# A graph and expert network on one core: dummy matmul counts without waits, a residual sum without its wait, and the router's mean as products of one column

## The chip, the core and the metric

One core of a Trainium2 chip. The kernel is one program with an order written out by hand for each engine (TensorE = PE, VectorE = DVE, ScalarE = ACT, GpSimd = POOL, SyncE = SP for DMAs) and with semaphores between them. The metric is the device time of one execution in microseconds, the median of several runs.

## The reference, cut to what matters

Four layers work on x, 128 nodes by 768 features in float32. In each, a graph step and a feed-forward step follow a layer norm and are added to x:

```python
x = x + L0_gnn(_layernorm(x), ...)      # attention over the graph, 8 heads and a second layer
x = x + L0_ffn(_layernorm(x)[None], ...)[0]
x = x + L1_gnn(_layernorm(x), ...)
...
x = x + L3_gnn(_layernorm(x), ...)
x = x + L3_ffn(_layernorm(x)[None], ...)[0]
```

The last step holds a small router, of which the change touches the second layer:

```python
e = _gelu(_ln(x, r_ln_g, r_ln_b) @ r_in_w.T + r_in_b)          # 128 x 512
g = jnp.mean(e[:, RESERVE:, :], axis=1, keepdims=True)         # one row of 512, the mean over nodes 1 to 127
f = jnp.concatenate([e, jnp.broadcast_to(g, e.shape)], axis=-1)
h1 = _gelu(f @ r_o1_w.T + r_o1_b)                              # 128 x 1024 by 1024 x 512
```

## The kernel before, in words

All weights come through a ring of eight slots that SyncE fills ahead. A stage's product takes xT, the transposed rows in six chunks of 128 features, as stationary operand and streams the weights (`product`, line 1339). The router, q and k use `product_T` (line 1682): the weights are stationary in blocks of 128x128 and the transposed activations stream 128 columns, so that the result is transposed already. Each float32 matmul shows as two records in the trace.

Between two stages lies a seam. VectorE adds the product to x in two parts (`add_residual`, 864), takes statistics of each part (673), then mean and variance. For a `normalise` (687) POOL computes the inverse root (`inverse_root`, 363), and VectorE writes the normalised rows xn in two halves of 384 columns (691). A `centre` (694) needs no root at once. TensorE then transposes or aggregates xn chunk by chunk: chunks 0 to 2 wait for the first half, 3 to 5 for the second (`in_halves`, 1328), ScalarE and VectorE copy the results to xT, and the next product starts.

While TensorE has nothing to do in a seam it runs dummies: `stay_warm(n)` (1286) issues n bfloat16 matmuls of 128x512 into a spare bank of PSUM. `warm_until(n, name, value)` (1292) issues n of them and then waits for a semaphore, mostly the variance or the inverse root. The dummies behind that wait so run only when VectorE or POOL has come that far. There are eight seams with dummies from the second stage on, plus one before comb is transposed (1527) and one between the router's transposes and its first product (1702).

POOL also computes `residual_bias(k, bias)` (405) for k = 2, 4 and 6: xb = x + bias, which is the base of the residual sum two steps later. It follows the inverse root of that seam in POOL's order (454, 463, 475) and waits for the residual and for both halves of xn. POOL's line 424 is the same sum for the first stage.

In the router, `node_or_mean` gives `product_T` eight chunks for each of four blocks of outputs: four of e (128 columns each) and four of the mean, a single column of `router_mean` read 128 times. ScalarE applies the Gelu with the bias `r_o1_b` (637). VectorE forms the mean (1210), then waits for q and adds its bias (1213), then for k (1215).

Of the kernel before, what the change touches and what calls it, by code (L numbers as in the profile page):

```python
# [18 lines left out]
ALU = mybir.AluOpType  # L19
# [3 lines left out]
P = 128  # L23
D = 768
C = D // P
# [74 lines left out]
def build(nc, a, out):  # L100

    ctx = ExitStack()
    with ctx:
# [157 lines left out]
        def wait(eng, name, value):  # L261

            if value >= 1:
                eng.wait_ge(s(name), value)
# [22 lines left out]
        def _(sp):  # L287
# [5 lines left out]
            def load_w1(h, par):  # L293

                if h >= 2:
                    sp.wait_ge(S["hprod"], h - 1)
                sp.dma_start(ring[:, par, :], a["gat_w1"][bass.ds(h, 1)].rearrange("o p n -> (o p) n")) \
                    .then_inc(S[f"w1_in{par}"], 16)

            def load_w2(h, par):  # L300

                if h >= 2:
                    sp.wait_ge(S["w2_used"], h - 1)
                sp.dma_start(ring[:, 2 + par, :], a["gat_w2"][bass.ds(h, 1)].rearrange("o p n -> (o p) n")) \
                    .then_inc(S[f"w2_in{par}"], 16)
# [51 lines left out]
        def _(pool):  # L357
# [47 lines left out]
            def residual_bias(k, bias):  # L405

                pool.wait_ge(s("residual"), k)
                pool.wait_ge(s("xn_ready"), 2 * k + 2 if k < 6 else 2 * k)
                pool.tensor_tensor(xb[:], x[:], bias, ALU.add).then_inc(s("xb_ready"), 1)
# [80 lines left out]
        def _(act):  # L490
# [23 lines left out]
            def head_rows(h, par):  # L514

                wait(act, "hprod", h + 1)
                if h >= 2:
# [113 lines left out]
            for f in range(4):  # L631
                act.wait_ge(s("rin_ps"), f + 1)
                nc.scalar.activation(h1[:, f * P:(f + 1) * P], bank(f % 2, P), ACT.Gelu, bias=col("r_in_b", f)) \
                    .then_inc(s("eT_ready"), 1)
            for f in range(4):
                act.wait_ge(s("ro1_ps"), f + 1)
                nc.scalar.activation(h1[:, 512 + f * P:512 + (f + 1) * P], bank(6 + f % 2, P), ACT.Gelu,
                                     bias=col("r_o1_b", f)).then_inc(s("h1T_ready"), 1)
            for f in range(2):
# [29 lines left out]
        def _(dve):  # L669
# [77 lines left out]
            def head_softmax(h, par):  # L747

                wait(dve, "score_row_ps", h + 1)
                wait(dve, "attn_ready", h)  # L750
                if h >= 1:
                    wait(dve, "attnT_ps", h)
# [14 lines left out]
            def head_z(h):  # L767

                wait(dve, "agg_ready", h + 1)
                wait(dve, "elu_ready", h)  # L770
                b1 = cols[:, C * h:C * h + C]
                nc.vector.tensor_tensor(g1[:].rearrange("p (c n) -> p c n", n=P),
                                        ps[:, 6 * WIN:6 * WIN + D].rearrange("p (c n) -> p c n", n=P),
                                        b1.unsqueeze(2).broadcast_to([P, C, P]), ALU.add).then_inc(S["z_ready"], 1)
                wait(dve, "z_ready", h + 1)
                nc.vector.tensor_scalar(g2[:], g1[:], 0.0, None, ALU.min).then_inc(S["z_neg"], 1)

            def head_elu(h, par):

                wait(dve, "z_exp", h + 1)  # L780
                if h >= 2:
# [430 lines left out]
            dve.wait_ge(s("q_ps"), 1)  # L1212
            biased_T(g2[:], 2 * WIN, col("bq")).then_inc(s("q_ready"), 1)
            dve.wait_ge(s("k_ps"), 1)
            biased_T(g3[:], 4 * WIN, col("bk")).then_inc(s("k_ready"), 1)
# [67 lines left out]
        def _(pe):  # L1283
# [7 lines left out]

            def warm_until(n, name, value):

                stay_warm(n)
                pe.wait_ge(s(name), value)

            def T_at(c):
# [54 lines left out]
            def head_product(n, par, in_value, after_first=None, halfway=None):  # L1352

                pe.wait_ge(S[f"w1_in{par}"], in_value)
                if n >= 2:
                    pe.wait_ge(S["h_rows"], n - 1)
# [125 lines left out]

            wait(pe, "attnT_ready", 9)
            warm_until(9, "var_ready", 2)
            stay_warm(1)
            transpose_rows(xn, "xn_ready", in_halves(2))
# [39 lines left out]
            last.then_inc(s("l0_weights_used"), 1)  # L1526
            stay_warm(1, 0)

# [8 lines left out]

            pe.wait_ge(s("adj_ready"), 2)
            warm_until(7, "var_ready", 3)
            warm_until(4, "rstd_ready", 3)  # L1540
            stay_warm(2)
            aggregate(xn, adj1T, "xn_ready", in_halves(3))
            product(3, U_L1, "l1_w", 0, "rows_ps")


            warm_until(5, "var_ready", 4)
            stay_warm(1)
            transpose_rows(xn, "xn_ready", in_halves(4))
# [64 lines left out]
            pe.wait_ge(s("w_quantised"), 2)  # L1613
            warm_until(5, "var_ready", 5)
            warm_until(4, "rstd_ready", 5)
            stay_warm(2)
            transpose_rows(xn, "xn_ready", in_halves(5))
# [54 lines left out]

            warm_until(6, "var_ready", 8)
            warm_until(4, "rstd_ready", 9)
            stay_warm(2)
            aggregate(xn, adj1T, "xn_ready", in_halves(6))
# [19 lines left out]

            warm_until(5, "var_ready", 9)
            warm_until(4, "rstd_ready", 10)
            warm_until(6, "rstd_ready", 11)
            stay_warm(2)  # L1700
            transpose_hats(g1, "zhat_ready", "zhatT_ps")
            stay_warm(6, 3)
            wait_unit(pe, U_RIN)
# [6 lines left out]
            pe.wait_ge(s("gmean_ready"), 1)  # L1710
            gmean = cell("router_mean", 4)

            def node_or_mean(c):

                return h1[:, c * P:(c + 1) * P] if c < 4 else gmean[:, c - 4:c - 3].broadcast_to([P, P])

            product_T(unit(U_RO1, "r_o1", "p (c n) -> p c n", c=8), 6, 4, node_or_mean, "ro1_ps", emptied="h1T_ready")
            wait_unit(pe, U_K)
# [48 lines left out]
            for lo, hi in HALVES:  # L1767
# [5 lines left out]
                last.then_inc(s("wo_ps"), 1)  # L1773
            warm_until(5, "var_ready", 10)
            warm_until(4, "rstd_ready", 12)
            stay_warm(2)
            transpose_hats(g4, "hhat_ready", "hhatT_ps")
# [86 lines left out]
```

## Time and profile before

| | before |
|---|---|
| median of three runs | 380.83 us (380.63 to 381.44) |
| the profiled execution's own time | 380.83 us |
| its span in the profile | 379.0 us |
| TensorE busy | 350.3 us, 92% |
| VectorE busy | 181.0 us, 48% |
| ScalarE busy | 59.7 us, 16% |
| GpSimd busy | 43.3 us, 11% |
| dummies (line 1290) | 102, busy 30.1 us, 435 ns the mean record |
| mean granted TensorE clock | 0.977 of full speed |

Times are in microseconds from the start of the span. A row of the timeline gives start, length, engine, line, what is written and read, and how many instructions are merged (x9); in brackets the engine's idle time ahead of it and what ended it. Matmuls are pipelined: the length of one record (0.38 us for a dummy) is longer than the distance to the next. PEclk is the granted clock, 1.00 for 2.4 GHz and 0.50 for 1.2 GHz.

### The profile page before, as it was taken

What the parts mean: (1) busy time and instruction counts of PE and PEld (TensorE: products, weight loads), DVE (VectorE), ACT (ScalarE), POOL (GpSimd) and SP (SyncE); (2) the same over time, 40 slices, a digit from 0 to 9 for tenths busy, and PEclk for the clock granted to TensorE, in tenths of its full rate; (3) what the DMA queues carried; (4) which work ended last, traced back from release to release, by engine and by line L of the source; (5) the groups of instructions that cost most, each with busy time, mean ns of one, the idle gap of its engine ahead of it and who ended that gap; (6) DMA issues with size and microseconds to landing.
All of it is one profiled execution on the core that took longest, in us unless ns stands there. A gap on an engine that the chain in (4) does not pass through costs nothing.

```text
span 379.0 us, 4103 instructions
## 1 busy us (share of the span) xinstructions
PE 350.3 (92%) x1563; PEld 223.0 (59%) x1563; DVE 181.0 (48%) x540; ACT 59.7 (16%) x132; POOL 43.3 (11%) x71
## 2 busy tenths in 40 slices
PE   7999999899999999897899999871899999999797
PEld 3666665556575765454456555630465799976454
DVE  4926535595746654677636452346413310363411
ACT  2012110101120101021003210210011301261300
POOL 5900000010000002130120000412301100000100
PEclk9999999999999999999999999995699999999999
DMA  8999999898855171299999998934027500000001
GB/s 276 421 404 419 437 416 417 340 348 317 336 208 218 42 257 80 90 427 413 430 389 403 419 431 338 347 105 177 0 47 265 246 2 0 2 1 2 0 0 42
DMA packets 10453, 90.10 MB, mean 238 GB/s; under 512 B 2146, under 2 KB 2786, under 8 KB 6338
## 3 DMA queue, kind: packets, MB, share of 16 engines
q1 hardware_dynamic: 8238, 84.91, 56.1%
q0 software_dynamic: 800, 3.54, 2.5%
q10 hardware_dynamic: 1396, 1.40, 1.1%
q8 instruction: 12, 0.20, 0.2%
q14 instruction: 7, 0.06, 0.0%
HBM read 89.45 MB, written 0.39 MB: 237 GB/s over the span
## 4 chain that ended last, share of the span: by engine, by line
PE 83%; DVE 11%; issue 2%; POOL 2%; ACT 1%; DVEq 0%; POOLq 0%
PE ps L1403 14%; PE ps L1369 13%; PE ps L1347 10%; PE ps L1693 8%; PE ps L1290 5%; PE ps L1562 4%; PE ps L1581 4%; PE ps L1391 3%; PE ps L1432 2%; PE ps L1772 2%; PE ps L1744 2%; PE ps L1470 2%; DVE stats L676 2%; PE ps L1315 1%; DVE x L870 1%
## 5 line engine op out<-in xcount | busy, mean ns | idle before, releaser
L1369 PE MATMUL ps<-ring,xT 128*128 128x512 f32 (+1 forms) x168 | 56.4, 486 | 0.0
L1403 PE MATMUL ps<-ring,h 128*128 128x512 f32 (+1 forms) x168 | 55.6, 486 | 0.0
L1403 PEld LDWEIGHTS ps<-ring,h 128*128 128x128 f32 x168 | 31.2, 190 | 21.9 <-issue 20.1
L1369 PEld LDWEIGHTS ps<-ring,xT 128*128 128x128 f32 x168 | 30.8, 191 | 19.2 <-issue 17.4
L1347 PE MATMUL ps<-ring,xT 128*128 128x512 f32 (+1 forms) x120 | 39.6, 486 | 0.1
L1290 PE MATMUL ps<-shiftm 128*128 128x512 bf16 x102 | 30.1, 435 | 5.1 <-POOL shiftm L385 2.1
L1347 PEld LDWEIGHTS ps<-ring,xT 128*128 128x128 f32 x120 | 22.4, 190 | 16.0 <-issue 14.7
L367 POOL TENSOR_TENSOR rstd<-var,mhalf 128x1 f32<-128x1 f32 x10 | 6.5, 646 | 170.0 <-DVE var L684 142.1
L742 DVE CUSTOM_DVE_ANT_0 g<-h,avec 128x768 f32<-128x768 f32 x9 | 8.6, 958 | 35.6 <-ACT h L492 24.2
L1290 PEld LDWEIGHTS ps<-shiftm 128*128 128x128 bf16 x102 | 10.3, 109 | 22.1 <-issue 6.1
L830 DVE TENSOR_SCALAR ring<-ring,idxb,ewb 128x128 bf16<-128x128 bf16 x99 | 22.5, 310 | 0.0
L492 ACT ACTIVATE h<-ps 128x768 f32<-128x768 f32 (+3 forms) x18 | 11.6, 657 | 59.5 <-PE ps L1369 16.2
L492 ACT ACTIVATE xT<-ps 128x256 f32<-128x256 f32 (+2 forms) x22 | 8.7, 393 | 77.0 <-PE ps L1306 38.9
L1693 PE MATMUL ps<-g,ring 128*128 128x128 f32 x144 | 16.4, 275 | 0.0
L1693 PEld LDWEIGHTS ps<-g,ring 128*128 128x128 f32 x144 | 16.2, 192 | 0.0
L1581 PE MATMUL ps<-ring,h 128*128 128x512 f32 (+1 forms) x48 | 16.2, 490 | 0.0
L1562 PE MATMUL ps<-ring,xT 128*128 128x384 f32 x48 | 16.1, 488 | 0.0
L1581 PEld LDWEIGHTS ps<-ring,h 128*128 128x128 f32 x48 | 8.9, 190 | 6.6 <-issue 6.1
L1391 PEld LDWEIGHTS ps<-attnT,h 128*128 128x128 f32 x96 | 12.0, 192 | 0.4
L1562 PEld LDWEIGHTS ps<-ring,xT 128*128 128x128 f32 x48 | 8.9, 190 | 5.6
L870 DVE TENSOR_TENSOR x<-ps,xb 128x512 f32<-128x512 f32 (+1 forms) x8 | 4.4, 553 | 16.0 <-PE ps L1347 12.7
L1391 PE MATMUL ps<-attnT,h 128*128 128x128 f32 x96 | 12.0, 275 | 0.0
(332 smaller groups left out, 446.3 us busy)
## 6 DMA issues: line engine op xcount, KB each, us to landing
ring<-in_gat_w SPq DMA_DIRECT2D x15, 2304.0 KB, 10.8
avec<-in_gat_a SPq DMA_DIRECT2D x9, 768.0 KB, 9.1
ring<-in_l_w SPq DMA_DIRECT2D x3, 2304.0 KB, 34.8
ring<-in_gat_w SPq DMA_DIRECT2D x6, 384.0 KB, 6.6
ring<-in_l_w SPq DMA_DIRECT2D x2, 1152.0 KB, 6.5
ring<-in_l1f_w1a SPq DMA_DIRECT2D x1, 2304.0 KB, 21.2
ring<-in_l1f_w1b SPq DMA_DIRECT2D x1, 2304.0 KB, 25.8
ring<-in_l1f_w2a SPq DMA_DIRECT2D x1, 2304.0 KB, 30.8
```

Source lines behind the costliest of these rows:

```text
L492: return nc.scalar.activation(dst, src, ACT.Copy)
L742: link(nc.vector.tensor_tensor_reduce(g3[:], hp, avec[:, 0:D], 1.0, 0.0, ALU.mult, ALU.add, alpha[:, par, 0:1]))
L830: last_ = nc.vector.tensor_scalar(oh_src[:, 1 + k, e, :], iotab, idxb[:, 1, e:e + 1], ewb[:, k, e:e + 1], ALU.is_equal, ALU.mult)
L870: ins = nc.vector.tensor_tensor(x[:, lo:hi], part, base[:, lo:hi], ALU.add)
L1290: mm(bank(spare), some[:, 0:P], some[:, 0:WIN], start=True, stop=True)
L1347: last = mm(ps[:, at + lo:at + hi], xT[:, c, :], w[:, c, lo:hi], start=(c == 0 and not biased), stop=(c == C - 1))
L1369: last = mm(ps[:, at + lo:at + hi], xT[:, c, :], w[:, c, lo:hi], start=(c == 0), stop=(c == C - 1))
L1391: last = mm(ps[:, 6 * WIN + c * P:6 * WIN + (c + 1) * P], h1[:, par * D + c * P:par * D + (c + 1) * P], attnT[:, par, :], start=True, stop ...
L1403: last = mm(ps[:, 4 * WIN + lo:4 * WIN + hi], h2[:, par * D + c * P:par * D + (c + 1) * P], w[:, c, lo:hi], start=False, stop=False)
L1562: last_ = mm(bank(g, H0), xT[:, c, :], weights[:, c, lo:lo + H0], start=(c == 0), stop=(c == C - 1))
L1581: last_ = mm(ps[:, lo:hi], h2[:, g * H0 + c * P:g * H0 + (c + 1) * P], weights[:, 3 * (g % 2) + c, lo:hi], start=False, stop=(g == 3 and c ...
L1693: last_ = mm(to, weights[:, c, o * P:(o + 1) * P], operand(c), start=(c == 0), stop=(c == chunks - 1))
```

## The change

- In every seam `warm_until` is gone. One `stay_warm(n)` stands in its place, with no wait among its dummies: 9+1 become 15 (line 1484), 7+4+2 become 11 (1538), 5+1 become 8 (1548), 5+4+2 become 11 (1614), 6+4+2 become 13 (1673), 5+4+6+2 become 12 (1697), 5+4+2 become 11 (1774).
- Before comb is transposed 1 becomes 7 (1527). The six dummies ahead of the router's first product (1702) are gone.
- `residual_bias` no longer waits for xn.
- The router's mean is multiplied first, as 16 matmuls of one column; VectorE adds the bias to the four resulting columns, in its order between q's bias and k's; TensorE waits for that, then runs the four chunks of e; ScalarE takes the sum as the bias of its Gelus.
- Helpers get tests on the type of their arguments. All arguments are integers, so the same instructions are issued.

```diff
             def residual_bias(k, bias):
                 pool.wait_ge(s("residual"), k)
-                pool.wait_ge(s("xn_ready"), 2 * k + 2 if k < 6 else 2 * k)
                 pool.tensor_tensor(xb[:], x[:], bias, ALU.add).then_inc(s("xb_ready"), 1)
...
+            act.wait_ge(s("ro1_bias"), 1)
             for f in range(4):
                 act.wait_ge(s("ro1_ps"), f + 1)
                 nc.scalar.activation(h1[:, 512 + f * P:512 + (f + 1) * P], bank(6 + f % 2, P), ACT.Gelu,
-                                     bias=col("r_o1_b", f)).then_inc(s("h1T_ready"), 1)
+                                     bias=cell("ro1_bias", 4)[:, f:f + 1]).then_inc(s("h1T_ready"), 1)
...
             biased_T(g2[:], 2 * WIN, col("bq")).then_inc(s("q_ready"), 1)
+            dve.wait_ge(s("ro1g_ps"), 1)
+            nc.vector.tensor_tensor(cell("ro1_bias", 4), bank(6, 4), col("r_o1_b"), ALU.add).then_inc(s("ro1_bias"), 1)
             dve.wait_ge(s("k_ps"), 1)
...
-            warm_until(9, "var_ready", 2)
-            stay_warm(1)
+            stay_warm(15)
             transpose_rows(xn, "xn_ready", in_halves(2))
...
             last.then_inc(s("l0_weights_used"), 1)
-            stay_warm(1, 0)
+            stay_warm(7, 0)
             pe.wait_ge(s("comb_ready"), 1)
...
-            warm_until(7, "var_ready", 3)
-            warm_until(4, "rstd_ready", 3)
-            stay_warm(2)
+            stay_warm(11)
             aggregate(xn, adj1T, "xn_ready", in_halves(3))
...
             transpose_hats(g1, "zhat_ready", "zhatT_ps")
-            stay_warm(6, 3)
             wait_unit(pe, U_RIN)
...
-            product_T(unit(U_RO1, "r_o1", "p (c n) -> p c n", c=8), 6, 4, node_or_mean, "ro1_ps", emptied="h1T_ready")
+            w = unit(U_RO1, "r_o1", "p (c n) -> p c n", c=8)
+            for f in range(4):
+                for c in range(4):
+                    last = mm(bank(6, 1, f), w[:, 4 + c, f * P:(f + 1) * P], cell("router_mean", 4)[:, c:c + 1],
+                              start=(c == 0), stop=(c == 3))
+            last.then_inc(s("ro1g_ps"), 1)
+            pe.wait_ge(s("ro1_bias"), 1)
+            product_T(w[:, 0:4, :], 6, 4, lambda c: h1[:, c * P:(c + 1) * P], "ro1_ps", emptied="h1T_ready")
```

## Rows read from the trace of the kernel before

**Rows 1.** Page, part 4: the chain that ended last, shares by engine.

```profile
PE 83%; DVE 11%; issue 2%; POOL 2%; ACT 1%; DVEq 0%; POOLq 0%
```

**Rows 2.** Timeline (start us, us, engine, line), the seam at 160.

```profile
160.57 2.10 PE L1290 MATMUL ps<-shiftm 128*128 128x512 bf16 x9
...
163.49 0.88 PE L1306 MATMUL ps<-shiftm,xn 128*128 128x128 f32 x6
```

**Rows 3.** Timeline, the turn of comb at 182.

```profile
181.62 0.38 PE L1290 MATMUL ps<-shiftm 128*128 128x512 bf16 x1
...
182.16 0.28 PE L1530 MATMUL ps<-shiftm,comb 128*11 128x128 f32 x1 [0.17 <-DVE comb L1023]
```

**Rows 4.** Timeline, the seam at 184.

```profile
184.30 1.68 PE L1290 MATMUL ps<-shiftm 128*128 128x512 bf16 x7
...
186.69 0.56 POOL L367 TENSOR_TENSOR rstd<-var,mhalf 128x1 f32<-128x1 f32 x1 [19.93 <-DVE var L684]
...
187.29 0.87 DVE L691 TENSOR_SCALAR xn<-x,mv,rstd 128x384 f32<-128x384 f32 x2 [0.68 <-POOL rstd L367]
...
187.97 1.50 PE L1315 MATMUL ps<-adj1T,xn 128*128 128x128 f32 x12
```

**Rows 5.** Timeline, the seam at 236.

```profile
236.06 1.24 PE L1290 MATMUL ps<-shiftm 128*128 128x512 bf16 x5
...
239.03 0.82 PE L1306 MATMUL ps<-shiftm,xn 128*128 128x128 f32 x6
```

**Rows 6.** Timeline, the seam at 267.

```profile
267.40 5.45 PE L1290 MATMUL ps<-shiftm 128*128 128x512 bf16 x12
...
270.13 0.55 POOL L367 TENSOR_TENSOR rstd<-var,mhalf 128x1 f32<-128x1 f32 x1 [5.67 <-DVE var L684]
...
272.64 1.62 PE L1315 MATMUL ps<-adj1T,xn 128*128 128x128 f32 x12
```

**Rows 7.** Timeline, the router seam at 290.

```profile
290.92 1.24 PE L1290 MATMUL ps<-shiftm 128*128 128x512 bf16 x5
...
295.66 0.94 PE L1324 MATMUL ps<-shiftm,g 128*128 128x128 f32 x6
...
296.42 1.05 DVE L712 TENSOR_SCALAR xT<-ps,cols 128x128 f32<-128x128 f32 x3 [0.42 <-PE ps L1324]
...
297.73 1.50 PE L1693 MATMUL ps<-xT,ring 128*128 128x128 f32 x12
```

**Rows 8.** Line 776 (min/median/max ns); timelines of VectorE and POOL.

```profile
L776 DVE TENSOR_SCALAR g<-g x8: 559/560/1837, 31.4 to 142.0; 128x768 f32<-128x768 f32 x8
...
77.36 1.84 DVE L776 TENSOR_SCALAR g<-g 128x768 f32<-128x768 f32 x1
...
76.97 1.81 POOL L424 TENSOR_TENSOR xb<-x,row 128x768 f32<-128x768 f32 x1 [30.04 <-DMA bias<-in_fc_b]
...
163.18 0.65 POOL L367 TENSOR_TENSOR rstd<-var,mhalf 128x1 f32<-128x1 f32 x1 [2.94 <-DVE var L697]
163.81 1.80 POOL L448 TENSOR_TENSOR g<-g 11x768 f32<-11x768 f32 x1
```

**Rows 9.** Timelines at 312 and 329; line 1489 (min/median/max ns).

```profile
312.02 1.06 PE L1693 MATMUL ps<-cells,ring 128*128 128x128 f32 x8
...
329.50 0.16 DVE L1219 TENSOR_TENSOR cells<-ps,rows 128x4 f32<-128x4 f32 x1 [2.03 <-PE ps L1728]
...
L1489 PE MATMUL ps<-gatew,xT x12: 257/257/278, 164.4 to 165.6; 128*128 128x9 f32 x12
```

**Rows 10.** TensorE's timeline; windows (busy by engine, granted clock PEclk).

```profile
70.69 0.33 PE L1383 MATMUL ps<-shiftm,att 128*128 128x128 f32 x1 [1.73 <-DVE att L764]
...
252.49 1.55 PE L1650 MATMUL ps<-avec,ones 1*128 1x512 f32 x4
...
255.80:256.00 0.20, 0.00 (x0) 0.00 (x0) 0.20 (x1) 0.00 (x0) 0.14 (x1) 0.50 1.29 553
...
272.80:273.00 0.20, 0.20 (x4) 0.20 (x3) 0.00 (x0) 0.00 (x0) 0.20 (x1) 0.83 0.00 0
```

More of the change, by code:

```diff
@@ L261, in wait @@
         def wait(eng, name, value):
-            if value >= 1:
+            if not isinstance(value, int) or value >= 1:
                 eng.wait_ge(s(name), value)
@@ L293, in load_w1 @@
             def load_w1(h, par):
-                if h >= 2:
+                if not isinstance(h, int) or h >= 2:
                     sp.wait_ge(S["hprod"], h - 1)
@@ L300, in load_w2 @@
             def load_w2(h, par):
-                if h >= 2:
+                if not isinstance(h, int) or h >= 2:
                     sp.wait_ge(S["w2_used"], h - 1)
@@ L516, in head_rows @@
                 wait(act, "hprod", h + 1)
-                if h >= 2:
+                if not isinstance(h, int) or h >= 2:
                     wait(act, "agg_ready", h - 1)
@@ L750, in head_softmax @@
                 wait(dve, "attn_ready", h)
-                if h >= 1:
+                if not isinstance(h, int) or h >= 1:
                     wait(dve, "attnT_ps", h)
@@ L770, in head_z @@
                 wait(dve, "elu_ready", h)
-                b1 = cols[:, C * h:C * h + C]
+                if isinstance(h, int):
+                    b1 = cols[:, C * h:C * h + C]
+                else:
+                    b1 = cols[:, bass.ds(h * C, C)]
                 nc.vector.tensor_tensor(g1[:].rearrange("p (c n) -> p c n", n=P),
@@ L780, in head_elu @@
                 wait(dve, "z_exp", h + 1)
-                if h >= 2:
+                if not isinstance(h, int) or h >= 2:
                     wait(dve, "w2_used", h - 1)
@@ L1290, in stay_warm @@
                     mm(bank(spare), some[:, 0:P], some[:, 0:WIN], start=True, stop=True)
-            def warm_until(n, name, value):
-                stay_warm(n)
-                pe.wait_ge(s(name), value)
             def T_at(c):
@@ L1354, in head_product @@
                 pe.wait_ge(S[f"w1_in{par}"], in_value)
-                if n >= 2:
+                if not isinstance(n, int) or n >= 2:
                     pe.wait_ge(S["h_rows"], n - 1)
@@ L1538, in _ @@
             pe.wait_ge(s("adj_ready"), 2)
-            warm_until(7, "var_ready", 3)
-            warm_until(4, "rstd_ready", 3)
-            stay_warm(2)
+            stay_warm(11)
             aggregate(xn, adj1T, "xn_ready", in_halves(3))
             product(3, U_L1, "l1_w", 0, "rows_ps")
-            warm_until(5, "var_ready", 4)
-            stay_warm(1)
+            stay_warm(8)
             transpose_rows(xn, "xn_ready", in_halves(4))
@@ L1613, in _ @@
             pe.wait_ge(s("w_quantised"), 2)
-            warm_until(5, "var_ready", 5)
-            warm_until(4, "rstd_ready", 5)
-            stay_warm(2)
+            stay_warm(11)
             transpose_rows(xn, "xn_ready", in_halves(5))
@@ L1670, in _ @@
                 mm(ps[:, lo:hi], bitsT[0:BIT, 0:P], w_out_q[:, lo:hi], start=True, stop=True).then_inc(s("rows_ps"), 1)
-            warm_until(6, "var_ready", 8)
-            warm_until(4, "rstd_ready", 9)
-            stay_warm(2)
+            stay_warm(13)
             aggregate(xn, adj1T, "xn_ready", in_halves(6))
@@ L1695, in product_T @@
                         last_.then_inc(s(signal), 1)
[L1697 to L1700, printed above, removed]
+            stay_warm(12)
             transpose_hats(g1, "zhat_ready", "zhatT_ps")
-            stay_warm(6, 3)
             wait_unit(pe, U_RIN)
@@ L1710, in _ @@
             pe.wait_ge(s("gmean_ready"), 1)
-            gmean = cell("router_mean", 4)
-            def node_or_mean(c):
-                return h1[:, c * P:(c + 1) * P] if c < 4 else gmean[:, c - 4:c - 3].broadcast_to([P, P])
-            product_T(unit(U_RO1, "r_o1", "p (c n) -> p c n", c=8), 6, 4, node_or_mean, "ro1_ps", emptied="h1T_ready")
+            w = unit(U_RO1, "r_o1", "p (c n) -> p c n", c=8)
[6 more added lines that the diff above has]
+            product_T(w[:, 0:4, :], 6, 4, lambda c: h1[:, c * P:(c + 1) * P], "ro1_ps", emptied="h1T_ready")
             wait_unit(pe, U_K)
@@ L1773, in _ @@
                 last.then_inc(s("wo_ps"), 1)
-            warm_until(5, "var_ready", 10)
-            warm_until(4, "rstd_ready", 12)
-            stay_warm(2)
+            stay_warm(11)
             transpose_hats(g4, "hhat_ready", "hhatT_ps")
```

## The prediction

> **What bounds the kernel now.** I read the page first: TensorE is busy for 92% of a span of 379.0 us, and the chain of work that ended last is 83% TensorE, 11% VectorE [rows 1]. So a matmul group made longer or shorter shows in full, as long as it lies on that chain. The exception is the seam between two stages. There the chain leaves TensorE for VectorE and GpSimd: last product of a stage, residual sum, statistics, variance, inverse root (GpSimd), normalised rows, and back to TensorE. The timeline of the seams shows what TensorE does meanwhile: the dummy matmuls of line 1290, split by waits. What counts at a seam is which comes later, the last dummy or the first half of the normalised rows.
>
> The change has three kinds of edits: dummy counts without waits, POOL's xb sum set free, and the router's mean product taken apart.
>
> **The dummies.** At the fast clock a dummy starts 0.215 us after the one before it: nine take 2.10 us, of which the last is 0.38 alone, so eight steps fill 1.72 [rows 2].
>
> Seam at 160 (line 1484, 9+1 become 15): they start at 160.57 and the transposes would start at 160.57 + 15 x 0.215 = 163.80, not at 163.49 [rows 2]: +0.3.
>
> Before the turn of comb (line 1527, 1 becomes 7): they start at 181.62 and hold TensorE to 181.62 + 1.5 = 183.13, while the turn now starts at 182.16, the moment VectorE has comb [rows 3]. Nothing covers this; the turn, the last product, the residual and all after it wait: +0.97. I bound it by 0.9 and 1.0.
>
> Seam at 184 (line 1538, 7+4+2 become 11) without any other effect: the dummies end at 184.30 + 2.37 = 186.67, so the aggregation could start when the first half of xn is there, 187.29 + 0.48 + 0.04 = 187.81 (0.48 is my estimate for the first half, a little over half of the pair's 0.87, since the second starts before the first ends), not at 187.97 [rows 4]: -0.16. The seam at 236 has the same pattern and 5+4+2 become 11 too [rows 5]: again -0.16 by itself. The seams at 197 (5+1 become 8) and 350 (5+4+2 become 11) come to 0 and -0.1 in this way.
>
> Seam at 267 (line 1673, 12 become 13): TensorE stands at the low level here, and its 12 dummies take 5.45 us, 0.427 from start to start [rows 6]. Thirteen end at 267.40 + 5.55 = 272.95, the aggregation starts now at 272.64: +0.3.
>
> Router seam (line 1697, 17 become 12): the transposes start at 295.66 on VectorE's half, before and after: 0. The six dummies behind them go; the router's first product then starts when VectorE's third affine piece ends, 296.42 + 1.05 + 0.05 = 297.52, not at 297.73 [rows 7]: -0.2.
>
> Sum of the dummies with nothing else: 0.3 + 0.97 - 0.16 - 0.16 + 0 - 0.1 + 0.3 - 0.2 = +0.95, about 1.0 us.
>
> **POOL's xb sum (lines 408, 409).** It takes 1.81 us, as its twin of line 424 does [rows 8], and now starts after xn is complete. Without the wait, POOL's queue holds only the residual's semaphore, long fulfilled, so the sum follows the inverse root at once: POOL's line 448 started 0.02 us before the record of line 367 ahead of it ended, its waits having been met [rows 8]. At the seam at 184 that is 187.24, while VectorE's first half of xn starts at 187.29 [rows 4]. Queued behind the sum on POOL are only DMA issues of rows needed much later, so getting it done earlier gains nothing. What it may cost: one row of before shows such a meeting. VectorE's line 776 takes 0.56 us, eight times but one; the one lay beside POOL's line 424 (76.97 to 78.78), took 1.84 and ended 0.42 after POOL [rows 8]. So VectorE stood until POOL was through and then behaved as if started 0.14 before POOL's end. Line 691 is the same kind (float32 tensor_scalar, SBUF to SBUF). Then the first half of xn ends at 187.24 + 1.81 - 0.14 + 0.48 = 189.39 and the aggregation starts at 189.44 instead of 187.97: +1.47. At the seam at 236 the same: 240.50, not 239.03 [rows 5]: +1.47. At the seam at 267: POOL from 270.67 to 272.48 [rows 6], first half at 272.82 + 0.04, which lies under the 13 dummies that end at 272.95: nothing more. Against the sum above (where the two seams stood at -0.32) this is 2 x (1.47 + 0.16), +3.2. Bounds: 0, where VectorE gets in first and POOL stands instead, and 3.2; if POOL gets in between the halves, the second half comes late by about the same (1.3 each). I take 3.2, since POOL has the lead of 0.05 us and line 776 lost its whole overlap.
>
> The Trainium skill ("SBUF — State Buffer", "SBUF: two separate sides") says that the one of the two that starts first holds their common port for its whole instruction and the other blocks. By that rule a lead of 0.05 us decides between +3.2 and nothing, which is why the second keeps a chance below.
>
> **The router's mean.** Now 32 products of 128 columns; each is two records, and eight records take 1.06 us, of which the last is 0.27 alone, so 0.112 each: the 16 with the mean cost 3.58 us, the 16 with the nodes as much [rows 9]. After, the mean's 16 have one column. The nearest rows are line 1489's, 9 columns and the same 128x128 float32 weights: 12 records that start from 164.4 to 165.6, so 0.11 each or a little over [rows 9]. The weight loads set the pace there, not the columns. So 16 x 2 x 0.114 = 3.65: +0.1. New is the wait for ro1_bias: the last mean record (0.25 us) must end, VectorE adds (0.04 + 0.16 for 128x4 from PSUM, line 1219 [rows 9]), TensorE starts 0.05 later without weights loaded ahead: 0.50 less the ordinary pace of 0.11, some +0.4. VectorE is free then: its q sum (0.96 us) is done well within the 3.6. Behind the wait on TensorE stand the nodes' part, k, and everything after. Scalar's four Gelus (0.37 each) keep pace with 0.9 per group. Sum +0.5; bounds -3.1 (columns set the pace: 3.58 / 128 = 0.03 us are left of the mean's part, 3.5 less, with the wait's 0.4 against it) and +0.7.
>
> The Trainium skill ("TensorE: Matmul & The Clock Gate", "Wait — 56ns, not 53.3ns?") says that matmuls of few columns start down to some 25 ns apart. By that figure the mean's 32 records would take 2.8 us less, an estimate; line 1489's records of 9 columns speak against it.
>
> **The clock.** The cover that the waits gave is gone: TensorE now stands idle where dummies ran behind the waits. In the trace it idled 1.73 us before 70.69 and stayed at 2.4 GHz (1.00); after its last matmul at 254.04 the granted clock fell to 0.50, 1.2 GHz, at 255.80, 1.8 us on [rows 10]. The new gaps: 186.8 to 189.44, 2.6 us; at the seam at 236, from 236.06 + 11 x 0.215 + 0.17 = 238.6 to 240.50, 1.9 us; at the router from 293.7 to 295.66, 2.0 us, and 0.9 more just behind the transposes [rows 4, 5, 7]. Each is longer than the gap that was survived and as long as what was fatal once. Price of one fall: the level came back at 272.9 after 5.4 us of unbroken work from 267.40 at half rate [rows 6, 10], so at most 2.7 us; part of the low time passes in the gap or beside VectorE's work, so I take 1.9. I expect one fall of three, likeliest in the longest gap: +1.9, bounds 0 and 5.4 (two full ones).
>
> **Sum:** 1.0 + 3.2 + 0.5 + 1.9 = +6.6. The profiled execution took 380.83 us, 1.83 around its span of 379.0, and equals the median of the three runs: 387.4.
>
> **Rivals.**
> 1. POOL first, clock stays high. For it: no gap between 1.8 and 6 us in this trace tells what happens. 387.4 - 1.9 = 385.5.
> 2. VectorE gets in first at all seams, so POOL stands and nobody waits for it. For it: the difference in starts is 0.05 us, less than either instruction's start-up may differ; against it, POOL's queue runs ahead of its engine [rows 8] while VectorE must be told first. Also the gap at 184 is then 1.0 us, so only the router's is in danger. 380.83 + 1.0 + 0.5 = 382.3.
> 3. The other side: the mean's products cost by their columns. In place of 3.58 us they take next to nothing, and the stretch at 311 to 318 shrinks by 3.5 less the new wait's 0.4. It makes the kernel faster from the point where the rest costs under 3.1, so only beside rival 2: 382.3 - 0.1 - 3.5 = 378.7. With POOL first and one fall it leaves 383.8. For it: TensorE streams 127 columns fewer in each; against it: line 1489's rows.
> 4. Two or three falls: 389 to 390.
>
> **Chances.** Forecast with one fall 0.42; rival 1 0.25; rival 2 0.14; rival 3 0.06 (0.03 of it faster than before); rival 4 0.13. A difference of 0.2% (0.76 us) is about what a measurement can tell here. Faster 0.04, within it 0.05, slower 0.91. The range leaves out the upper part of rival 4 and the lower ends of 2 and 3: 382.2 to 389.3; the forecast's own is 386.3 to 388.3.
>
> **What would show it.** Line 409's three sums start at the end of line 367 and xn's first half takes about 2.1 us instead of 0.48 in two seams (three, counting the covered one); if it stays at 0.48 and line 409 grows longer, rival 2 holds. The turn of comb starts about 1.5 us after the last product of line 1522. The mean's 32 records stand 0.11 apart, and TensorE is idle 0.3 to 0.5 us behind them. The granted clock shows 0.50 in a stretch after 187, 238 or 294. The prediction is wrong if VectorE isn't held, if the one-column records come much closer together, or if the time is below 382.

## The result, and the profile after

| | before | changed |
|---|---|---|
| timed executions | 380.75 us median (380.63 to 381.44) | 397.01 us median (395.05 to 398.86) |
| ratio | | 1.042 (95% interval 1.036 to 1.048) |
| the profiled execution's own time, its span | 380.83, 379.0 us | 393.6, 391.8 us |
| mean granted TensorE clock in it | 0.977 | 0.952 |

The kernel became 16 us slower; forecast were 6.6, and the range ended at 389.3. Even the profiled execution, the quickest of the changed kernel in this comparison, lies above it. A second comparison on another chip gave 394.68 against 381.93 (1.034, 1.029 to 1.038). Medians in this text are of all executions of a comparison, and a ratio and its interval leave out those more than 1.5% above the quickest of the same kernel.

The page of the changed kernel: parts 1, 2 and 4.

```profile
PE 358.7 (92%) x1564; PEld 231.0 (59%) x1564; DVE 185.1 (47%) x541; ACT 59.7 (15%) x132; POOL 43.9 (11%) x71
...
PEclk9999999999999999999899999885799696999999
...
PE 74%; issue 12%; DVE 10%; POOL 2%; ACT 1%; DVEq 0%; POOLq 0%
```

TensorE's busy share is still 92%, and its busy time grew by 8.4 us for 1564 records where there were 1563. The clock's line shows where. Before, it dips in one place only; now a share is below 9 in slices 20 (around 190), 26 to 29 (245 to 280), and in two places between 300 and 335.

**The seams at 160, at comb, and at 184** (timeline), for [rows 2 to 4]:

```profile
160.19 3.40 PE L1295 MATMUL ps<-shiftm 128*128 128x512 bf16 x15
...
163.43 0.82 PE L1306 MATMUL ps<-shiftm,xn 128*128 128x128 f32 x6
...
181.49 1.67 PE L1295 MATMUL ps<-shiftm 128*128 128x512 bf16 x7
...
183.00 0.27 PE L1529 MATMUL ps<-shiftm,comb 128*11 128x128 f32 x1
...
185.13 2.55 PE L1295 MATMUL ps<-shiftm 128*128 128x512 bf16 x11
...
187.52 0.56 POOL L367 TENSOR_TENSOR rstd<-var,mhalf 128x1 f32<-128x1 f32 x1 [21.14 <-DVE var L684]
...
188.06 1.79 POOL L408 TENSOR_TENSOR xb<-x,row 128x768 f32<-128x768 f32 x1
188.12 2.44 DVE L691 TENSOR_SCALAR xn<-x,mv,rstd 128x384 f32<-128x384 f32 x2 [0.68 <-POOL rstd L367]
...
190.13 2.66 PE L1315 MATMUL ps<-adj1T,xn 128*128 128x128 f32 x12 [2.45 <-DVE xn L691]
...
192.59 8.54 PE L1347 MATMUL ps<-ring,xT 128*128 128x512 f32 x24
```

From the first dummy to the transposes are 3.24 us, where there were 2.92: +0.32. From the first dummy there to the turn of comb are 1.51, where there were 0.54: +0.97. POOL's sum starts 0.06 us ahead of xn, the pair takes 2.44 instead of 0.87, and from the first dummy to the aggregation are 5.00 instead of 3.67: +1.33. Up to here these are the forecast's terms. TensorE stood for the 2.45 us in the bracket. Then come twelve aggregation records in 2.66 us, not 1.50: that is the clock.

**The router** (timeline), for [rows 7 and 9]:

```profile
297.56 2.75 PE L1295 MATMUL ps<-shiftm 128*128 128x512 bf16 x12
...
302.31 0.96 PE L1324 MATMUL ps<-shiftm,g 128*128 128x128 f32 x6 [1.99 <-DVE g L1198]
...
304.26 8.30 PE L1685 MATMUL ps<-xT,ring 128*128 128x128 f32 x48 [0.99 <-DVE xT L712]
...
320.43 3.95 PE L1703 MATMUL ps<-cells,ring 128*128 128x1 f32 x32
...
324.42 0.16 DVE L1218 TENSOR_TENSOR cells<-ps,cols 128x4 f32<-128x4 f32 x1 [2.83 <-PE ps L1703]
...
324.64 6.57 PE L1685 MATMUL ps<-h,ring 128*128 128x128 f32 x32 [0.25 <-DVE cells L1218]
```

TensorE stands 1.99 us ahead of the transposes and 0.99 behind them. The first 48 product records take 8.30 us, where the 0.112 of [rows 9] would give 5.4. The 32 one-column records take 3.95 us, where [rows 9] give 3.58 for the mean's part. But the nodes' 32 records behind them take 6.57 us, where that pace would give 3.6 again.

How much this part costs can be read from q's first record to k's first. Timelines of the changed kernel (the first two rows) and of the kernel before (the last two):

```profile
312.39 8.20 PE L1685 MATMUL ps<-g,ring 128*128 128x128 f32 x72
...
331.05 8.20 PE L1685 MATMUL ps<-g,ring 128*128 128x128 f32 x72
...
303.08 8.20 PE L1693 MATMUL ps<-g,ring 128*128 128x128 f32 x72
...
318.27 8.20 PE L1693 MATMUL ps<-g,ring 128*128 128x128 f32 x72
```

That is 18.66 us where there were 15.19: +3.47, for a forecast of 0.5.

**The clock** (windows of the changed kernel: length; busy time of PE, PEld, DVE, ACT and POOL; PEclk, DMA share, GB/s), for [rows 10]:

```profile
190.00:190.40 0.40, 0.27 (x2) 0.27 (x3) 0.40 (x2) 0.00 (x0) 0.40 (x1) 1.00 0.75 323
190.60:193.60 3.00, 3.00 (x13) 2.48 (x12) 0.42 (x1) 0.77 (x2) 0.88 (x2) 0.50 0.98 418
194.00:198.00 4.00, 4.00 (x11) 1.76 (x10) 0.00 (x0) 0.00 (x0) 0.00 (x0) 1.00 1.01 352
245.20:248.20 3.00, 2.84 (x13) 1.80 (x12) 0.32 (x1) 0.51 (x2) 0.38 (x1) 0.50 0.93 349
...
303.20:309.60 6.40, 5.41 (x26) 5.37 (x26) 1.87 (x6) 2.15 (x7) 0.00 (x0) 0.50 0.44 173
...
320.40:323.40 3.00, 3.00 (x30) 3.00 (x29) 0.96 (x1) 0.00 (x0) 0.00 (x0) 1.00 0.00 0
323.80:330.20 6.40, 6.15 (x29) 6.06 (x30) 0.16 (x1) 0.77 (x3) 0.00 (x0) 0.50 0.00 0
```

Besides the stretch after 255 (here after 262) that the kernel had before, there are four new stretches at 1.2 GHz: behind the seams at 184 and 236, behind the router's seam, and one that begins at 323.6, before the one-column products end, with TensorE busy without a pause since 304.26. The gap at 236 (timeline) was shorter than forecast, 1.74 us and not 1.9:

```profile
244.25 1.10 PE L1306 MATMUL ps<-shiftm,xn 128*128 128x128 f32 x6 [1.74 <-DVE xn L691]
```

**How much is clock.** Every execution comes with span and mean granted clock; 2 x (1 - clock) x span is its time at 1.2 GHz. Before: 2 x 0.023 x 379.0 = 17.4 us. Changed kernel, five executions: 37.6 to 47.7, median 41.0 us, at a median span of 394.1. The added 23.6 us of half speed are at most 11.8 us of the 15.1 that the median span grew, since part of the low time passes while TensorE waits. At least 3.3 us are left for the dummies, the hold and the wait, for which the forecast had 4.7.

### The profile page after: what moved, and what is told of

The parts are those of the page before. It is cut to its first block, busy times and chain, and to the rows that moved or that the text cites. A ratio compares the mean times of both kernels' runs of the same rounds, so it can differ in the third digit from the quotient of the medians.

```text
span 391.8 us, 4106 instructions
## 1 busy us (share of the span) xinstructions
PE 358.7 (92%) x1564; PEld 231.0 (59%) x1564; DVE 185.1 (47%) x541; ACT 59.7 (15%) x132; POOL 43.9 (11%) x71
## 4 chain that ended last, share of the span: by engine, by line
PE 74%; issue 12%; DVE 10%; POOL 2%; ACT 1%; DVEq 0%; POOLq 0%
PE ps L1403 14%; PE ps L1369 13%; PE ps L1347 10%; PE ps L1685 8%; PE ps L1295 4%; PE ps L1391 3%; PE ps L1762 2%; PE ps L1432 2%; PE ps L1734 2%; PE ps L1470 2%; PE ps L1315 2%; POOL rstd L367 1%; DVE ring L833 1%; DVE xn L691 1%; PE ps L1703 1%
## 5 line engine op out<-in xcount | busy, mean ns | idle before, releaser
L1347 PEld LDWEIGHTS ps<-ring,xT 128*128 128x128 f32 x120 | 22.8, 194 | 16.3 <-issue 15.0
L1295 PE MATMUL ps<-shiftm 128*128 128x512 bf16 x103 | 28.6, 432 | 2.1 <-POOL shiftm L385 2.1
L873 DVE TENSOR_TENSOR x<-ps,xb 128x512 f32<-128x512 f32 (+1 forms) x8 | 4.4, 552 | 17.0 <-PE ps L1347 13.7
L1206 DVE TENSOR_TENSOR g<-ps,cols 128x768 f32<-128x768 f32 x2 | 1.9, 957 | 21.5 <-PE ps L1685 21.5
```

The lines of the kernel that those rows point to most:

```text
L1295: mm(bank(spare), some[:, 0:P], some[:, 0:WIN], start=True, stop=True)
L1347: last = mm(ps[:, at + lo:at + hi], xT[:, c, :], w[:, c, lo:hi], start=(c == 0 and not biased), stop=(c == C - 1))
```

## The experiments

The differences below are between the medians of one comparison; "low" is the time at 1.2 GHz by the formula above. The kernel before has medians of 381.9 to 382.1 us on these chips, with some 17.4 us low in its quickest executions (380.2 to 381.2) and 20.5 or more in most.

**One part at a time.** The theory was that idle gaps and the one-column stretch lower the clock; its rival was that each part costs its own waits alone.

```diff
 # mean alone: the kernel before with the router part only
-            product_T(unit(U_RO1, "r_o1", "p (c n) -> p c n", c=8), 6, 4, node_or_mean, "ro1_ps", emptied="h1T_ready")
+            for f in range(4):
+                for c in range(4):
+                    last = mm(bank(6, 1, f), w[:, 4 + c, f * P:(f + 1) * P], cell("router_mean", 4)[:, c:c + 1],
+                              start=(c == 0), stop=(c == 3))
+            last.then_inc(s("ro1g_ps"), 1)
+            pe.wait_ge(s("ro1_bias"), 1)
+            product_T(w[:, 0:4, :], 6, 4, lambda c: h1[:, c * P:(c + 1) * P], "ro1_ps", emptied="h1T_ready")
```

> The kernel before with only the router's mean part changed. Theory A (the one-column products don't hold the clock: in the changed kernel it fell 3.1 us after they began, though TensorE was busy throughout): the granted clock falls in or right behind the 32 records of one column, the nodes' part and k run at 1.2 GHz for 3.4 to 7 us, and the time is 380.75 + 0.5 for the wait + 3.0 = 384.3 (383 to 385). Theory B (only idle gaps lower the clock; here the work before is dense, so it stays): 380.75 + 0.5 = 381.3 and no fall around 311 to 325.

Measured 385.99 us, +4.0 (ratio 1.014, 1.007 to 1.020). Timeline of its profiled execution, with 389.79 us the longest of the four:

```profile
316.61 4.36 PE L1718 MATMUL ps<-cells,ring 128*128 128x1 f32 x32
```

and its windows, with the same columns as above:

```profile
316.60:319.20 2.60, 2.60 (x26) 2.60 (x25) 0.96 (x1) 0.00 (x0) 0.00 (x0) 1.00 0.00 0
319.60:326.20 6.60, 6.35 (x30) 6.26 (x30) 0.16 (x1) 0.73 (x2) 0.00 (x0) 0.50 0.00 0
```

No gap comes before: q's products ran back to back at full clock, and 2.7 us after the first one-column record the clock fell. From q's first record to k's first are 18.66 us here too. So the fourth fall belongs to the mean part. The same execution had three falls more, at 166, 176 and 248, in stages that are the kernel's of before to the instruction: where the clock falls isn't fixed by the program alone.

```diff
 # dummies alone: only the counts, waits gone
-            warm_until(7, "var_ready", 3)
-            warm_until(4, "rstd_ready", 3)
-            stay_warm(2)
+            stay_warm(11)        # and so in every seam
```

> The kernel before with only the dummy counts changed and their waits gone. Theory A (gaps of 2 us and more lower the clock): the gaps at 184 and 236 are some 1.0 us, as nothing holds VectorE, and survive; that at the router's seam is 2.0 and 0.9 us and falls: 380.75 + 1.0 (own cost, mostly the comb seam) + 2.8 = 384.5. Theory B (the clock falls only where POOL holds VectorE back): 381.7. If small gaps are fatal too, two falls more at 184 and 236: 388.

Measured 382.93, +1.0 (1.0045, 1.002 to 1.007), the forecast's sum for the dummies. It is not own cost only: its profile has a fall at 246 that the profile of before has not, in a stage that the edit leaves alone, and the low stretch behind it is 3.4 us shorter (259.8 to 273.4). The router's gap of 1.99 and 1.01 us stands in its trace too, and no fall followed it; of six profiled executions with that gap, four had a fall behind it. My 2.8 us for it was wrong here.

```diff
 # xb alone: only the wait of the sums
-                pool.wait_ge(s("xn_ready"), 2 * k + 2 if k < 6 else 2 * k)
```

> The kernel before with only the wait of the xb sums removed; the dummies keep their waits, so TensorE idles only some 1.4 us after them. Theory A (each price is VectorE held for POOL's sum, the clock follows from longer gaps): the pair of xn takes 2.44 us in place of 0.87 in three seams, +1.3 at 184, +1.3 at 236, +0.1 at 267, no new fall: 383.5. Theory B (the hold alone is enough for a fall): +1.5 more for each, 386.5.

Measured 384.54, +2.6 (1.008, 1.004 to 1.011). Its median time at the low clock is 16.8 us, not above that of before. The price is the hold, where dummies behind a wait leave TensorE a pause of only 1.2 us. Timeline:

```profile
186.62 1.47 PE L1289 MATMUL ps<-shiftm 128*128 128x512 bf16 x6 [0.69 <-DVE var L683]
...
187.19 1.79 POOL L408 TENSOR_TENSOR xb<-x,row 128x768 f32<-128x768 f32 x1
187.24 2.45 DVE L690 TENSOR_SCALAR xn<-x,mv,rstd 128x384 f32<-128x384 f32 x2 [0.68 <-POOL rstd L367]
...
189.26 1.60 PE L1314 MATMUL ps<-adj1T,xn 128*128 128x128 f32 x12 [1.17 <-DVE xn L690]
```

The three parts cost 4.0 + 1.0 + 2.6 = 7.6 us one by one, and 12.8 to 16.3 together.

**Two parts together, and one taken back.**

```diff
 # dummies and xb: the changed kernel without its mean part
 # xb wait back: the changed kernel with
+                pool.wait_ge(s("xn_ready"), 2 * k + 2 if k < 6 else 2 * k)
```

> The changed kernel without its mean part: dummy counts and the freed xb sum together. Alone they cost 1.0 and 2.6 us. Theory A (together they open gaps of 2.6 us at 184 and 1.9 us at 236 that neither opens alone, and the clock falls there): more than their sum, 3.6 + 3 to 5 = 6.6 to 8.6 us over the kernel before, with granted clock 0.50 right after the seams at 184 and 236. Theory B (the rest of the 16 us comes from the mean part acting on the others): 3.6 us, no fall there.

Measured 391.18, +9.1 (1.025, 1.021 to 1.028), against 3.6 for the two apart. Timeline:

```profile
186.76 2.55 PE L1289 MATMUL ps<-shiftm 128*128 128x512 bf16 x11
...
191.76 2.47 PE L1314 MATMUL ps<-adj1T,xn 128*128 128x128 f32 x12 [2.45 <-DVE xn L690]
```

and windows:

```profile
186.00:192.00 6.00, 3.55 (x16) 1.42 (x15) 4.75 (x8) 0.00 (x0) 2.85 (x3) 1.00 0.99 417
192.40:195.60 3.20, 3.20 (x11) 2.29 (x11) 0.42 (x1) 0.77 (x2) 0.71 (x2) 0.50 0.98 417
```

The dummies end early and POOL holds VectorE: a gap of 2.45 us, which neither edit makes alone, and the clock at 0.50 right behind it.

> The changed kernel with the wait on xn back in front of the xb sums. Theory A: the pair of xn takes 0.87 us again, gaps at 184 and 236 shrink to 1.0 us and the falls behind them go: 2.6 + 3 to 5 us less than the changed kernel, 390 us. Theory B (gaps don't matter, only the hold): 2.6 us less, 394.4.

Measured 385.92, +3.9 over before (1.011, 1.005 to 1.017), some 11 us under the first comparison of the changed kernel and 8.8 under the second. I had expected 7 us less. The pair of xn takes 0.87 us again and TensorE's gap at 184 is 0.98 us; the median low time is 24.2 us, where the changed kernel has 41.0; half of that difference is 8.4 of the 11 us. So beside its own 2.6 us the hold cost up to 8 us more through the clock, by this estimate. One part of that is not explained: its profile lacks the falls behind 184 and 236, whose gaps the edit shortens, but also the one at the router, whose gaps (1.99 and 1.02 us) it leaves as they were.

**The mean's products.**

```diff
 # mean with full columns: the changed kernel with
-                    last = mm(bank(6, 1, f), w[:, 4 + c, ...], cell("router_mean", 4)[:, c:c + 1], ...)
+                    last = mm(bank(6, P, f * P), w[:, 4 + c, ...],
+                              cell("router_mean", 4)[:, c:c + 1].broadcast_to([P, P]), ...)
 # mean with dummies: the kernel "mean alone" with, behind the products of f = 0, 1 and 2,
+                if f < 3:
+                    stay_warm(2, 7)
```

> The changed kernel with its 16 mean products 128 columns wide (the mean read 128 times, as before), still ahead of the nodes' part and with the same wait for the bias. Theory A (the columns hold the clock): the same pace of 0.112 us a record, no fall at 323, 3 us less than the changed kernel: 393.9 against 397.0. Theory B (the fall came from the waiting or from the phase after the earlier fall): no difference, 397.

Measured 392.73, 4.3 us under the changed kernel's first median; its four executions run from 388.24 to 394.79 us (ratio to before by the two quickest 1.021, 1.013 to 1.029). The two medians come from different comparisons, and against the second median of the changed kernel (394.68) it is 2.0, so the time alone says little. The profile says more: with the same wait of 0.25 us for the bias, but 128 columns, the clock stayed at 1.00 there, the nodes' 32 records took their 3.84 us, and from q's first record to k's first are 15.70 us:

```profile
324.21 3.74 PE L1703 MATMUL ps<-cells,ring 128*128 128x128 f32 x32
...
328.21 3.84 PE L1685 MATMUL ps<-h,ring 128*128 128x128 f32 x32 [0.25 <-DVE cells L1218]
```

> The kernel before with the router's mean as one-column products, as in the experiment of the mean alone (4.0 us slower), but with two dummies behind each of the first three groups of four products: 6 x 0.215 = 1.3 us of work added. Theory A (the one-column records don't count as work that holds the clock; real columns between them do): no fall around 311 to 325 and 0.5 + 1.3 = 1.8 us over the kernel before. Theory B (the fall comes from the wait for the bias or from the clock's own course): 4.0 + 1.3 = 5.3 us over, fall as before.

Measured 382.94, +1.0 (1.003, 1.001 to 1.005), though it does 1.3 us more than the mean alone, which cost 4.0. Timeline of the last group of eight, and of the nodes' records:

```profile
315.55 0.95 PE L1718 MATMUL ps<-cells,ring 128*128 128x1 f32 x8
...
316.75 3.84 PE L1696 MATMUL ps<-h,ring 128*128 128x128 f32 x32 [0.25 <-DVE cells L1216]
```

and windows:

```profile
311.80:316.70 4.90, 4.62 (x39) 4.17 (x38) 1.12 (x2) 0.00 (x0) 0.00 (x0) 1.00 0.00 0
316.70:320.40 3.70, 3.65 (x32) 3.65 (x33) 0.00 (x0) 1.10 (x3) 0.00 (x0) 1.00 0.00 0
```

With the wait for the bias still there, the clock stays, and the nodes' 32 records take 3.84 us, not 6.57. From q's first record to k's first are 16.63 us, 1.44 more than before, of which the six dummies are some 1.3. With the row of full columns this decides between the theories: it was the unbroken run of one-column records, not the wait.

**All gaps filled.**

```diff
 # the changed kernel with full columns, and
-            stay_warm(11)   # seam at 184
+            stay_warm(23)
-            stay_warm(11)   # seam at 236
+            stay_warm(19)
-            stay_warm(12)   # router
+            stay_warm(21)   # and stay_warm(5, 3) behind its transposes
```

> The changed kernel with every new gap filled by dummies (23 for 11 at 184, 19 for 11 at 236, 21 for 12 at the router, and 5 between its transposes and its first product) and the mean products 128 columns wide; VectorE is still held by POOL and comb still waits for 7 dummies. Theory A (everything beyond 2.6 + 1.5 us is clock): no fall but the one at 255, as before, and 380.75 + 4.5 = 385.3. Theory B (the excess lies in waits): over 390.

Measured 387.69, +5.6 (1.017, 1.010 to 1.024); its profiled execution took 385.44, as expected to 0.2 us, and has no fall but the one of before. Its windows:

```profile
186.00:190.50 4.50, 4.50 (x22) 1.96 (x20) 3.71 (x7) 0.00 (x0) 2.52 (x3) 1.00 1.04 438
190.60:200.00 9.40, 9.40 (x39) 6.01 (x39) 2.26 (x5) 0.77 (x2) 1.33 (x3) 1.00 0.98 386
300.00:312.00 12.00, 12.00 (x103) 11.16 (x103) 3.00 (x9) 3.68 (x10) 0.00 (x0) 1.00 0.29 119
```

Two of its four executions took 389.4 and 390.9 with lower mean clocks. Filling the new gaps removes most of the excess, not all.

**Who holds whom.**

```diff
 # xb after short ops: the kernel before with
-                pool.wait_ge(s("xn_ready"), 2 * k + 2 if k < 6 else 2 * k)
+                link(pool.memset(cell("pool_scrap"), 0.0))
+                link(pool.memset(cell("pool_scrap"), 0.0))
```

> The kernel before with the xb sums freed as in the experiment of the xb sum alone, but two short memsets (a scrap column, not used) ahead of each, so that POOL starts the sum some 0.3 us after VectorE began the first half of xn. Theory A (whichever instruction of the two starts first keeps the other out for its whole length): the first half keeps its 0.48 us, the sum's record gets longer than 1.81, and the second half is held until the sum ends, the pair taking 2.2 to 2.8 us; TensorE starts the first three chunks on time and waits before the fourth. Theory B (POOL always wins against line 691): both halves late, as with the sum at once. Theory C (they share and each slows): no half stands still, the pair takes 1.2 to 1.6.

Measured 385.39, +3.5 (1.008, 1.004 to 1.011). Timeline of the seam at 184:

```profile
188.37 0.48 DVE L692 TENSOR_SCALAR xn<-x,mv,rstd 128x384 f32<-128x384 f32 x1 [0.68 <-POOL rstd L367]
...
188.62 1.89 POOL L410 TENSOR_TENSOR xb<-x,row 128x768 f32<-128x768 f32 x1
...
189.05 0.83 PE L1316 MATMUL ps<-adj1T,xn 128*128 128x128 f32 x6
190.78 0.94 PE L1316 MATMUL ps<-adj1T,xn 128*128 128x128 f32 x6 [0.90 <-DVE xn L692]
```

It bears out theory A: the first half, which began 0.25 us ahead of the sum, takes its 0.48; the sum, begun while that half ran, takes 1.89, not 1.79; the second half is held, the pair taking 2.36. TensorE begins three chunks on time and stands 0.90 us before the fourth. The sum grew by 0.10 us only, for 0.23 beside the first half, so that POOL stood still for that whole time is not shown. A lead for VectorE does not help as long as the sum falls between its halves. The Trainium skill ("SBUF — State Buffer", "SBUF: two separate sides") says that of a GpSimd instruction and a VectorE instruction that needs the port pair they share, whichever starts first has the pair for its whole length. By that rule a lead of 0.06 us was enough for POOL, and the trace agrees: 2.44 us for a pair of 0.87.

**The changed kernel again.**

> The changed kernel once more, for a second profile. Theory A (a gap of 2 to 2.6 us or the one-column stretch lowers the clock in most executions, but where it falls and how long it stays low differs from one to the next): falls again right behind the seams at 184, 236 and 290 or in the one-column stretch, not all the same lengths; time 394 to 399, and the span times the mean granted clock within 1 us of the first profile's 391.8 x 0.952 = 373.0. Theory B (the course is fixed by the program): the same five stretches of 3.4 to 17.4 us.

Measured 395.15 and 394.22 us. Its profile has falls at 168, 192, 247, 264, 305 and 325: the same five places as the first, and one at 168 that the first had not. Span times clock is 393.3 x 0.948 = 372.8, within 0.2 of the first profile's. But the clock is not all that differs: of the 1.6 us by which this span is longer, 0.9 are there before 90 us, with the clock at 1.00 in both, and the fall at 168 costs 0.6.

**A kernel that is faster than before.** The oldest low stretch, 255.8 to 272.9 in the kernel before, follows TensorE's pauses while VectorE quantises.

```diff
+            stay_warm(26)        # ahead of the bits' transposes
             pe.wait_ge(s("constants"), 2)
...
             last.then_inc(s("bit_ps"), 1)
+            stay_warm(18)
             pe.wait_ge(s("bits_ready"), 3)
...
-            warm_until(6, "var_ready", 8)
+            warm_until(12, "var_ready", 8)
```

> The kernel before with dummies in the quantiser's pauses: 26 before the bits are transposed, 18 before the last of them, 12 for 6 at the seam at 267. Theory A (idle time of TensorE at 254 to 267 is why the clock is low there): no fall at 255.8, the seam at 267 runs at 2.4 GHz and its aggregation starts when xn is there, some 1.5 us earlier; with the small matmuls before it 2.0 us less, 378.8. Theory B (the clock falls anyway in such a stretch, as bf16 dummies don't count enough): 44 dummies at 0.43 us hold TensorE beyond the bits and the kernel is 5 us slower.

Measured 380.69, -1.4 us (0.9966, 0.9941 to 0.9991). Windows of it:

```profile
243.90:247.30 3.40, 3.40 (x15) 3.22 (x16) 0.51 (x2) 0.77 (x2) 0.00 (x0) 0.50 0.83 319
...
256.00:261.50 5.50, 5.32 (x25) 2.23 (x23) 4.02 (x11) 0.00 (x0) 2.65 (x6) 1.00 0.86 369
268.00:273.00 5.00, 4.95 (x27) 2.52 (x26) 3.49 (x8) 0.11 (x1) 0.95 (x2) 1.00 0.00 0
```

The low stretch behind the quantiser is gone. One fall stands in this profile all the same, at 243.9 to 247.3, where the edit changes nothing. From the first dummy of the seam to the aggregation are 268.13 to 272.25, 4.12 us, where [rows 6] had 5.24: 1.1 less for an expected 1.5, and 1.4 in all for an expected 2.0.

```diff
 # filled and trimmed: as above, and
+            stay_warm(4, 1)      # ahead of the layer-0 transposes
+            stay_warm(2, 6)      # three times, and once stay_warm(1, 6), in pauses from 240 to 250
-            stay_warm(2)         # behind each inverse root
+            stay_warm(1)
-            stay_warm(6, 3)
+            stay_warm(5, 3)
```

> The kernel before with the quantiser's pauses filled (0.34% faster alone), further dummies in pauses of 0.4 to 1.3 us (4 ahead of the layer-0 hidden rows' transposes, 7 in the stage at 240 to 250), and one dummy less behind each inverse root and before the router's first product. Theory A (the clock also falls in some executions at 165 to 185 and at 244 to 248, where TensorE has only small matmuls; filling holds it): mean granted clock 0.995 to 1.00, time 378.2, 1.0% under the kernel before. Theory B (the added dummies delay the small matmuls behind them as much as they save): 380.7, as with the quantiser's pauses alone.

Measured 379.87, -2.1 us (0.9954, 0.9933 to 0.9976): faster than both kernels, by less than theory A's 1.0%. Its median low time is 3.8 us, where the quantiser's pauses filled alone left 5.3, but up to 13.7 in single executions; the profiled one (382.43) fell at 165, 186 and 360. So the added dummies don't exclude such falls, and that they make them rarer is not shown clearly.

## Why the prediction was wrong, by its steps

**Dummies, +1.0: right for the seams at full clock, the whole partly by luck.** With the starts of the same records in the traces of before and of the dummies alone set against each other, 160 cost 0.32, comb 0.96, 184 -0.14 and 236 -0.16 us, all as forecast. The seam at 267 did not cost 0.3 but gained 1.0, as the clock came back 3.0 us after its first dummy and not 5.5, and the fall at 246, for which the forecast has no term, cost 1.7. To that extent the match of the medians is luck. In the changed kernel the transposes of the router started at the same distance as before from the first dummy (4.75 and 4.74 us), its first product 0.1 earlier.

**The freed sum, +3.2 over the bare dummies: mechanism right, slightly large.** POOL first, by 0.06 us; the first half of xn ready 0.22 us after POOL's end and not the 0.34 that I took from line 776; +1.33 at 184 instead of +1.47. Nothing more at 267, where 13 dummies cover it: its aggregation came 0.14 us later against its first dummy, not 0.3, as the clock came back a little earlier.

**The mean, +0.5: its own work right, the step failed by what it left out.** It cost 3.47 us in both profiles of the changed kernel and in that of the mean alone, 2.03 with the xb wait back, and 0.51 with full columns (both profiles), where no fall came. I compared one-column and full products by their time alone. Time they share: where the clock stayed up (the changed kernel with the xb wait back has its 32 one-column records in 3.63 us) they stand 0.109 apart. The page "TensorE: Matmul & The Clock Gate" of the Trainium skill ("Wait — 56ns, not 53.3ns?") has few-column matmuls start down to 25 ns apart; with float32 weights of 128x128 loaded for each, the trace of the xb wait back shows 109, and the measurement decides. What I didn't ask was what 3.6 us of such records do to the clock. It fell 2.7 to 3.2 us after the first of them in three profiles (323.6 for a run from 320.43, 325.2 for one from 322.00, 319.3 for one from 316.61), and in the fourth with the unbroken run, that of "xb wait back", 4.7 us after it, when the nodes' records had begun (317.7 for 312.96), and the nodes' part then ran at half speed (k starts after the clock is back): some 3 us, a fall that my list of gaps didn't have.

**The clock, one fall of three at 1.9 us: this is the term that was mis-sized.** In the two profiles of the changed kernel all three gaps were followed by a fall, and the one-column run too. My evidence was one gap survived (1.73 us) and one not (1.8 us); from that a fall in each gap was as well founded as one in three. It said less than I took from it: the 1.8 us are what had passed when the clock fell, in a pause that went on to 6.05 us; and the gap at 236 came out at 1.74 us, as long as the 1.73 ahead of 70.69, which stands in all profiles here and was never followed by a fall. The length of the gap alone doesn't decide. The price of one varied as well: at 184 the stage took 1.76 us longer (stay at 0.50 from 190.5 to 193.9), at 236 1.4, at the router 2.8 (303.1 to 310.0), at the one-column run 3.0 (323.6 to 330.5). Sum 9.0 in place of 1.9. Of the 12.8 us by which the profiled execution is longer, that leaves 3.8 for the dummies, the hold and the wait, where the forecast had 4.7; 0.4 of the difference is that this execution was quicker by as much in its first 20 us. The timed ones had up to 10 us more at the low clock. Where is not shown for them; the second profile has a fall at 168, in a stage that the change doesn't touch. For such falls I had no term at all: I took the clock's course in one profiled execution as the program's own.

**The rivals.** "Two or three falls, 389 to 390", held at 0.13, named the right mechanism and stopped short of the fourth. "VectorE first" was wrong; "columns set the pace" was wrong.

**What stays open:** what decides that a gap is followed by a fall. In all four profiles with the longer gaps at 184 and 236 (both of the changed kernel, full columns, dummies and xb) both were followed by a fall, and no run has the gap at 236 without the one at 184, so what 1.74 us do by themselves is not shown. Open too is why the gap at the router was survived in two profiled executions of six, and what, besides chance, gives the four new falls together more than the parts show one by one. The part that the mean adds when the other two are there (397.0 or 394.7 less 391.2) is between 3.5 and 5.8 us, near its 4.0 alone.

## What to carry to other kernels

Dummy matmuls behind a wait follow a late engine; a fixed count doesn't. An edit that makes the other engine later and one that fixes the count cost more together than apart, so cost them together. And before a matmul stream is made narrow, ask what it does to the clock of the work behind it: the trace shows that in the pace of the next records, not in the narrow ones.

## What the runs showed of the hardware

- The granted clock fell while TensorE was busy without a pause, in or just behind a run of one-column float32 matmuls, in four profiles of four (2.7, 3.2, 3.2 and 4.7 us after the first record); it stayed at 2.4 GHz there in both profiles in which the run had 128 columns, and in the one with two dummies behind every eight records (3.84 us for the next 32 records instead of 6.57).
- The length of an idle gap did not by itself tell whether the granted clock fell: 1.73 us ahead of 70.69 never did in 14 profiles, 1.74 at 236 did in four of four (each with an earlier fall behind 184), and 1.99 and 1.0 at the router in four of six.
- The same instructions can keep the clock in one execution and lose it in another: the kernel before had no fall at 165 to 250 in its profile, while the experiment with the mean alone had three there, in identical instructions. In one comparison the executions of the kernel before stand at mean clocks of 0.964 to 0.977 and at 380.4 to 383.9 us.
- A POOL instruction over SBUF that starts 0.06 us ahead of a float32 tensor_scalar on VectorE costs it 1.57 us (2.44 for 0.87), and one that starts 0.25 us behind the first of two such instructions costs the second nearly as much (2.36 for both).
